# A first attention in three key parts, and butterfly stages multiplied into one matrix ahead of use

### Which function is being tuned?

```python
trans_q = jnp.einsum('bqh,oh->bqo', proj_q, W) + b
att_weights = jnp.einsum('bph,bqh->bpq', proj_p, trans_q)
att_norm = jax.nn.softmax(att_weights, axis=-1)
att_vec = jnp.einsum('bpq,bqh->bph', att_norm, proj_q)
out = jax.nn.relu(jnp.einsum('bph,oh->bpo', att_vec, W) + b)
```

```python
for stage in range(weights.shape[0]):          # 9 stages, s = 1, 2, 4, ... 256
    s = 2 ** stage
    nb = dim // (2 * s)
    yr = y.reshape(*lead, nb, 2, s)
    a, b = yr[..., 0, :], yr[..., 1, :]
    w = weights[stage].reshape(nb, s, 2, 2)
    na = w[..., 0, 0] * a + w[..., 0, 1] * b
    nb2 = w[..., 1, 0] * a + w[..., 1, 1] * b
    y = jnp.stack([na, nb2], axis=-2).reshape(*lead, dim)
```

### What does the change do?

In the first attention the seven blocks are grouped into parts of 2, 2 and 3. Each part has a maximum of its own, exponentials by it and an accumulator of its own in PSUM; the three are put together at the end with a factor for each. Scores use three PSUM banks in place of two.

Of the nine butterfly stages on either side, the seven that stay within a block of 128 become one dense matrix per block. An entry of that matrix is a product of seven weights, one on each stage along the only path between two positions; the host lays these weights out (7 arrays of 128x512 for either side), and GpSimd multiplies them, six products for each side. The two stages that cross blocks are as they were. TensorE has 3 steps for each side in place of 9, placed as 1, 1, 1 and 3 in its program. The state block is not touched.

```diff
+PARTS = [(0, 2), (2, 4), (4, 7)]
...
 FF = 512
 FB = FF // D
 STAGES = 9
-RING = 6
+NEAR = 7
 EPS = 1e-5
 RMS_EPS = 1e-6
...
+        paths = ctxT[:, 0:12 * FF].rearrange("p (i w) -> p i w", w=FF)
+        near_all = kT[:, :, :].rearrange("p g k -> p (g k)")[:, 8 * FF:10 * FF].rearrange("p (i w) -> p i w", w=FF)
+        across = kT[:, :, :].rearrange("p g k -> p (g k)")[:, 0:8 * FF].rearrange("p (i w) -> p i w", w=2 * FF)
 
         x = sb("x", T, D)
...
-        S_BANKS, T_BANKS, F_BANKS = (0, 1), (2, 3), (5, 6)
+        S_BANKS, T_BANKS, F_BANKS = (0, 1, 6), (2, 3), (5, 6)
+        O_BANKS = (4, 4, 5)
         TURN_BANKS, O_BANK = (4, 5, 6), 7
 
...
-        STEPS = [s for k in range(STAGES) for s in (("up", k), ("dn", STAGES - 1 - k))]
-
-        def mats_of(k):
-            return FB if k < STAGES - 2 else 2 * FB
+        STEPS = [("up", 0), ("dn", 0), ("up", 1), ("dn", 1), ("up", 2), ("dn", 2)]
+        ACROSS = {("up", 1): (0, 1), ("up", 2): (1, 2), ("dn", 0): (2, 2), ("dn", 1): (3, 1)}
 
         PIECES = [(0, 2), (2, 4), (4, 5), (5, 7)]
 
...
-            at = 0
+            sp.wait_ge(sem("fill_out"), len(FILLS))
+            sp.dma_start(paths[:, 0:NEAR, :], paths_in[:, 0:NEAR * FF]).then_inc(sem("paths_up"), 16)
+            sp.dma_start(paths[:, NEAR:12, :], paths_in[:, NEAR * FF:12 * FF]).then_inc(sem("paths_dn"), 16)
+            sp.wait_ge(sem("multiplied"), 2)
+            sp.dma_start(paths[:, 1:3, :], paths_in[:, 12 * FF:14 * FF]).then_inc(sem("paths_rest"), 16)
             sp.wait_ge(sem("s1"), DRAINS * PAIRS)
-            for i, (which, k) in enumerate(STEPS):
-                w = mats_of(k) * D
-                if i >= RING:
-                    sp.wait_ge(sem(f"{which}_step"), (i - RING) // 2 + 1)
-                sp.dma_start(bmats[:, i % RING, 0:w], bmats_in[:, at:at + w]).then_inc(sem(f"bmats_in{i % RING}"), 16)
-                at += w
+            for i in (2, 0, 3, 1):
+                sp.dma_start(across[:, i, :], across_in[:, 2 * FF * i:2 * FF * i + 2 * FF]).then_inc(sem(f"across_in{i}"), 16)
             sp.wait_ge(sem("x6"), 1)
             sp.dma_start(out.rearrange("t (h c) -> h t c", h=2), x6[:]).then_inc(sem("stored"), 16)
             sp.wait_ge(sem("stored"), 16)
@@ -319,6 +331,27 @@
...
+            made = [0]
+
+            def times(out_, a, b):
+
+                made[0] += 1
+                pool.tensor_tensor(out_, a, b, ALU.mult).then_inc(sem("multiplied"), 1)
+                pool.wait_ge(sem("multiplied"), made[0])
+
+            pool.wait_ge(sem("paths_up"), 16)
+            for j in range(1, NEAR - 1):
+                times(paths[:, 0], paths[:, 0], paths[:, j])
+            pool.wait_ge(sem("paths_dn"), 16)
+            for j in range(NEAR + 1, 12):
+                times(paths[:, NEAR], paths[:, NEAR], paths[:, j])
+            pool.wait_ge(sem("paths_rest"), 16)
+            times(paths[:, NEAR], paths[:, NEAR], paths[:, 1])
+            pool.wait_ge(sem("s1"), DRAINS * PAIRS)
+            times(near_all[:, 0], paths[:, 0], paths[:, NEAR - 1])
+            times(near_all[:, 1], paths[:, NEAR], paths[:, 2])
             rsqrt("t2")
             pool.wait_ge(sem("normed"), nth("t2"))
             link(pool.tensor_tensor(x7g[:], nm("t2"), wd("ln2_g"), ALU.mult))
...
             for j in range(7):
                 P, w = (D, 512) if j < 6 else (T, D)
-                s = scoresA[0:P, 512 * j:512 * j + w]
-                A(s, s, ACT.Exp, bias=nmax0[0:P], accum_out=lsum[0:P, j:j + 1]).then_inc(sem("exp0"), 1)
+                act.wait_ge(sem("nmax0"), part_of(j) + 1)
+                t = scoresA[0:P, 512 * j:512 * j + w]
+                A(t, t, ACT.Exp, bias=nmax0[0:P, part_of(j):part_of(j) + 1], accum_out=lsum[0:P, j:j + 1]).then_inc(sem("exp0"), 1)
             act.wait_ge(sem("nmaxM"), 1)
             A(w0[:], nmax0[:], ACT.Exp, scale=-1.0, bias=nmaxM[:]).then_inc(sem("w0"), 1)
             fill(2)
@@ -444,19 +473,19 @@
                 if g + 1 < PAIRS and c in (9, 11):
...
+            def score_out(b):
+
+                for j in range(*PARTS[b]):
+                    P, w = (D, 512) if j < 6 else (T, D)
+                    dve.wait_ge(sem("s0"), j + 1)
+                    dve.tensor_scalar(scoresA[0:P, 512 * j:512 * j + w], PS[0:P, S_BANKS[j % 3], 0:w], cp[0:P], None,
+                                      ALU.add, ALU.max, accum_out=cmax[0:P, j:j + 1]).then_inc(sem("s0_out"), 1)
+                dve.wait_ge(sem("s0_out"), PARTS[b][1])
+                dve.wait_ge(sem("constants"), CONSTANTS)
+                dve.tensor_reduce(nmax0[:, b:b + 1], cmax[:, PARTS[b][0]:PARTS[b][1]], X, ALU.max, negate=True).then_inc(sem("nmax0"), 1)
+
+            def weights_out(b):
+
+                for c in range(*PARTS[b]):
+                    w = 512 if c < 6 else D
+                    dve.wait_ge(sem("turned0"), c + 1)
+                    if c >= P_BUFS:
+                        dve.wait_ge(sem("pv0"), c - P_BUFS + 1)
+                    dve.tensor_copy(pT[:, c % P_BUFS, 0:w], PS[:, T_BANKS[c % 2], 0:w]).then_inc(sem("pT0"), 1)
+
+            score_out(0)
+            score_out(1)
+            weights_out(0)
+            score_out(2)
+            dve.wait_ge(sem("nmax0"), len(PARTS))
+            dve.tensor_reduce(nmaxP[:], nmax0[:], X, ALU.min).then_inc(sem("nmaxP"), 1)
+            weights_out(1)
+            dve.wait_ge(sem("nmaxP"), 1)
             dve.wait_ge(sem("nmax_other"), 1)
-            dve.tensor_tensor(nmaxM[:], PS[:, 7, 130:131], nmax0[:], ALU.min).then_inc(sem("nmaxM"), 1)
-            for c in range(7):
-                w = 512 if c < 6 else D
-                dve.wait_ge(sem("turned0"), c + 1)
-                if c >= 3:
-                    dve.wait_ge(sem("pv0"), c - 2)
-                dve.tensor_copy(pT[:, c % 3, 0:w], PS[:, T_BANKS[c % 2], 0:w]).then_inc(sem("pT0"), 1)
-
+            dve.tensor_tensor(nmaxM[:], PS[:, 7, 130:131], nmaxP[:], ALU.min).then_inc(sem("nmaxM"), 1)
+            weights_out(2)
             dve.wait_ge(sem("exp0"), 7)
-            dve.wait_ge(sem("constants"), CONSTANTS)
-            link(dve.reduce_sum(l0[:], lsum[:, 0:7], X))
+            for b, (lo, hi) in enumerate(PARTS):
+                dve.reduce_sum(l0[:, b:b + 1], lsum[:, lo:hi], X).then_inc(sem("l0"), 1)
+            dve.wait_ge(sem("l0"), len(PARTS))
             dve.wait_ge(sem("w0"), 1)
-            dve.tensor_tensor(wl[:], w0[:], l0[:], ALU.mult).then_inc(sem("wl"), 1)
+            link(dve.tensor_tensor(wl[:], w0[:], l0[:], ALU.mult))
+            dve.reduce_sum(l_sum[:], wl[:], X).then_inc(sem("l_sum"), 1)
             dve.wait_ge(sem("l_both"), 1)
             link(dve.reciprocal(rL[:], PS[:, 7, 132:133]))
-            link(dve.tensor_tensor(fac[:], w0[:], rL[:], ALU.mult))
+            link(dve.tensor_scalar(fac[:], w0[:], rL[:], None, ALU.mult))
+            dve.wait_ge(sem("pv0"), PARTS[1][1])
+            link(dve.tensor_scalar(o_sc[:], part_out(0, 0, D), fac[:, 0:1], None, ALU.mult))
+            link(dve.scalar_tensor_tensor(o_xy[:], part_out(1, 0, D), fac[:, 1:2], o_sc[:], ALU.mult, ALU.add))
             dve.wait_ge(sem("pv0"), 7)
-            dve.tensor_scalar(o_sc[:], PS[:, 4, 0:D], fac[:], None, ALU.mult).then_inc(sem("o_sc"), 1)
+            dve.scalar_tensor_tensor(o_sc[:], part_out(2, 0, D), fac[:, 2:3], o_xy[:], ALU.mult, ALU.add).then_inc(sem("o_sc"), 1)
...
-                    i, (which, k) = next(steps)
-                    m, mat = i // 2, bmats[:, i % RING, :]
-                    pe.wait_ge(sem(f"bmats_in{i % RING}"), 16 * (i // RING + 1))
+                    i, (which, m) = next(steps)
+                    if (which, m) in ACROSS:
+                        slot, flip = ACROSS[which, m]
+                        mat = across[:, slot, :]
+                        pe.wait_ge(sem(f"across_in{slot}"), 16)
+                    else:
+                        flip, mat = 0, near_all[:, which == "dn", :]
+                        pe.wait_ge(sem("multiplied"), 12 if which == "dn" else 11)
                     if m == 0:
                         pe.wait_ge(sem("bfly_in"), 16)
                     else:
-                        pe.wait_ge(sem("up_out" if which == "up" else "dn_out"), m)
+                        pe.wait_ge(sem(f"{which}_out"), m)
                     src = (up if which == "up" else dn)[m % 2]
                     for b in range(FB):
                         near = mat[:, D * b:D * b + D]
-                        far = mat[:, FB * D + D * b:FB * D + D * b + D]
-                        other = b ^ (1 << (k - STAGES + 2)) if k >= STAGES - 2 else b
-                        if which == "up" and m == STAGES - 1:
+                        far = mat[:, FB * D + D * b:FB * D + D * b + D] if flip else None
+                        if which == "up" and m == 2:
                             dst = PS[:, 5, D * b:D * b + D]
                             mm(dst, src[:, b, 0:D], near, start=True, stop=False)
```

(158 more changed lines are left out.)

3 lines of the change are left out of this document (removed).

### Where does the old version spend its time?

One profiled execution on the slowest core, in us unless ns is written; L12 is line 12 of the kernel. 1 busy time (PEld: TensorE's weight loads), 2 busy tenths in 40 slices (PEclk: granted clock), 3 DMA queues, 4 the chain that ended last, 5 costly groups with the idle time before them and its releaser, 6 DMA issues.

```text
span 187.1 us, 3494 instructions
## 1 busy us (share of the span) xinstructions
PE 158.6 (85%) x1384; PEld 105.8 (57%) x1384; DVE 104.0 (56%) x246; ACT 86.6 (46%) x173; POOL 23.3 (12%) x36
## 2 busy tenths in 40 slices
PE   0596998999679999879989989999798996999662
PEld 0322776336558832246755745777586893399452
DVE  2146434353632455087787877857632555999820
ACT  2002700331403555767957967898012456653501
POOL 2000000100222200000000000000030400859310
PEclk9999699558978999999999999999969999579855
DMA  4999992000000000000000000390003466032000
GB/s 115 384 405 421 406 268 89 0 2 4 0 0 0 4 2 0 0 4 0 4 0 4 0 0 5 91 352 9 4 20 92 129 173 207 0 108 63 0 0 7
DMA packets 5827, 15.76 MB, mean 84 GB/s; under 512 B 787, under 2 KB 1107, under 8 KB 5812
## 3 DMA queue, kind: packets, MB, share of 16 engines
q1 hardware_dynamic: 5812, 15.55, 24.6%
HBM read 15.51 MB, written 0.03 MB: 83 GB/s over the span
## 4 chain that ended last, share of the span: by engine, by line
PE 62%; DVE 16%; issue 10%; POOL 4%; DMA 3%; ACT 2%; SPq 1%; POOLq 0%; DVEq 0%; ACTq 0%
PE PS L988 8%; PE PS L965 7%; PE PS L815 7%; PE PS L847 6%; PE PS L1003 5%; PE PS L821 5%; PE PS L867 4%; PE PS L889 4%; DMA ctxT<-ctxT_in 3%; POOL scoresA L343 3%; DVE big L625 3%; PE PS L881 2%; DVE ctxT L769 2%; DVE pT L658 2%; DVE ctxT L765 1%
## 5 line engine op out<-in xcount | busy, mean ns | idle before, releaser
L290 POOL TENSOR_TENSOR rstd<-var_eps,half_power 64x1 f32<-64x1 f32 x11 | 6.1, 558 | 133.1 <-DVE var_eps L503 131.9
L625 DVE TENSOR_SCALAR_CACHE_REDUCE scoresA<-PS 128x1024 f32<-128x1024 f32 (+1 forms) x14 | 14.8, 1089 | 10.5 <-PE PS L965 9.5
L441 ACT ACTIVATE pT<-PS 128x512 f32<-128x512 f32 (+1 forms) x26 | 14.0, 542 | 13.3 <-PE PS L988 11.5
L658 DVE COPY pT<-PS 128x512 f32<-128x512 f32 x26 | 17.5, 687 | 4.6 <-PE PS L988 3.0
L625 DVE TENSOR_SCALAR_CACHE_REDUCE big<-PS 128x1024 f32<-128x1024 f32 (+1 forms) x14 | 14.8, 1087 | 7.2 <-PE PS L965 7.2
L1003 PE MATMUL PS<-pT,V 128*32 128x128 f32 x392 | 16.9, 279 | 0.5 <-DVE pT L658 0.3
L369 ACT ACTIVATE kT<-PS,p_second 128x512 f32<-128x512 f32 x12 | 8.2, 687 | 19.2 <-PE PS L815 19.2
L965 PE MATMUL PS<-kT,q_rep 32*128 32x512 f32 x96 | 13.7, 640 | 3.5 <-DVE big L625 2.1
L397 ACT ACTIVATE big<-big,nmax 128x1024 f32<-128x1024 f32 (+1 forms) x14 | 14.5, 1038 | 0.0
L397 ACT ACTIVATE scoresA<-scoresA,nmax 128x1024 f32<-128x1024 f32 (+1 forms) x14 | 14.5, 1034 | 0.0
L988 PEld LDWEIGHTS PS<-p_first,scoresA 128*128 128x128 f32 x98 | 10.5, 140 | 5.6 <-issue 3.1
(11 more groups left out here) (248 smaller groups left out, 270.7 us busy)
## 6 DMA issues: line engine op xcount, KB each, us to landing
kT<-bmats_in SPq DMA_DIRECT2D x14, 256.0 KB, 3.2
big<-ctxN_in SPq DMA_DIRECT2D x6, 512.0 KB, 10.4
ctxT<-ctxT_in SPq DMA_DIRECT2D x4, 512.0 KB, 5.9
kT<-bmats_in SPq DMA_DIRECT2D x4, 512.0 KB, 4.0
p_late<-late_in SPq DMA_DIRECT2D x1, 976.5 KB, 17.2
p_mats<-mats_in SPq DMA_DIRECT2D x1, 899.0 KB, 14.3
ctxT<-ctxT_in SPq DMA_DIRECT2D x3, 256.0 KB, 7.3
p_bfly<-bfly_in SPq DMA_DIRECT2D x1, 514.0 KB, 15.2
```

The source lines that it names most:

```text
L441: A(pT[:, n % P_BUFS, 0:w], PS[:, TURN_BANKS[n % T_BUFS], 0:w], ACT.Copy).then_inc(sem("pT_act"), 1)
L625: dve.tensor_scalar(scores[g % 2][:, lo:hi], banks[:, b:b + hi - lo], 0.0, None, ALU.add, ALU.max, accum_out=cmax1[:, g % 2, j:j + 1]).the ...
L658: dve.tensor_copy(pT[:, n % P_BUFS, 0:w], PS[:, TURN_BANKS[n % T_BUFS], 0:w]).then_inc(sem("pT_dve"), 1)
```

### How fast was the old version?

| | |
|---|---|
| time, median of 3 runs | 188.48 us (187.99 to 189.22) |
| profiled execution, its time | 189.17 us |
| its span | 187.1 us |
| TensorE matmul busy | 158.6 us (85%), 1384 instructions |
| VectorE busy | 104.0 us (56%) |
| ScalarE busy | 86.6 us (46%) |
| GpSimd busy | 23.3 us (12%), 36 instructions |
| moved by DMA | 15.76 MB |
| chain that ended last, by engine | PE 62%, DVE 16%, issue 10%, POOL 4%, DMA 3% |

### Faster or slower?

Run time went down by 3.8%.

| | kernel before | changed kernel |
|---|---|---|
| time, median of 4 runs | 188.43 us (187.99 to 189.22) | 181.9 us (180.48 to 183.89) |
| ratio | | 0.9624, interval 0.9554 to 0.9694 |
| profiled execution, its time | 189.17 us | 183.89 us |
| its span | 187.1 us | 181.6 us |
| TensorE matmul busy | 158.6 us, 1384 instructions | 150.6 us, 1288 instructions |

The change takes 3.8% off. The profiled execution was the slowest of the changed kernel's four. Of the 25 executions of the kernel before on record, 23 took 186.06 to 190.51 us, and two took 183.13 and 183.23 us at a mean granted clock of 0.934. Each time of a kernel here is the median of all executions of its series.

A forecast was written before the change was run, and what follows sets the result against it. It took dependent waits around the two attentions as the path, with TensorE bounding the second attention. First attention 3.4 us plus tail 4.6 us, 8.0 - 1.0 for GpSimd = 7.0 us less, so 181.5 us, range 178.5 to 186.

The forecast's parts named there:

- the butterfly's term: Behind the second attention: fewer TensorE stages between dependent steps, summed over turn, tanh and stages between, 4.6 us less.
- Two chunks of the first attention move among the scores: First attention: two chunks at 1.95 us each leave the path, about 3.9 us, less 0.5 us given back; sum 3.4 us.
- The turn behind the second attention is on time: Behind the second attention: the normalised row's turn waits behind one short stage instead of two, 2.0 us less.
- a lower clock in the tail: Tail: a less busy TensorE might be granted a lower clock; no size of its own, covered by the range.
- The tanh of the state block no longer waits for ScalarE's drains: State block: the tanh, held behind the convolution's end by ScalarE draining stages, starts earlier, 2.1 us less.
- The third term of the tail: Tail: the four stages between the turn and the tanh, counted as 0.5 us less.
- The stages beside the scan bring nothing: During the scan: the stages there are hidden already, so removing them brings nothing.
- GpSimd's twelve products slow VectorE: Second attention: about 21 us of GpSimd multiplications can hurt only through VectorE; 1.0 us charged.
- The rival of the forecast: Second attention: GpSimd holds up VectorE's drains by half, adding 10 us, about 191 us; chance of slower 0.09.

The follow-up runs named there:

- the second trace: The changed kernel with no edit, timed once more beside the kernel before: 181.38 us (180.44 to 182.41), trace span 180.1 us.

### Why was the prediction right, and where it was off?

The change was forecast to bring 7.0 us, to 181.5 us, and it measured 181.9 us, 6.5 us less. The main cause is the first attention in three parts. From the first score to its result, the kernel before took 22.97 us, and 22.52 us with only the butterfly changed (seven stages a side multiplied into one matrix, "the dense butterfly"); the six traces of kernels with the three parts took 19.13 to 19.91 us, on average 3.2 us less. In whole times, the kernel with the parts alone took 184.0 us and the one with the dense butterfly alone 186.32 us, where the kernel before took 188.34 us: 4.3 and 2.0 us less, by medians whose ranges overlap. The total was right in part by luck. By the traces the butterfly's term, 4.6 us in the tail behind the second attention, was forecast 3.0 to 3.5 us too high, the 1.0 us charged for GpSimd was not due, and 1.3 to 1.9 us of the measured gain lie outside the stretches that the change touches.

**Two chunks of the first attention move among the scores, 3.9 us, less 0.5 us for the combination: the sum right, its make-up not.** The two traces of the changed kernel fell by 3.5 and 3.6 us from the first score to the result, against the 3.4 us forecast; with the parts alone it was 19.91 us, 3.1 us less. In the changed kernel the exponentials begin at 12.09 us and TensorE turns chunks from 13.35 us on; in the kernel before the exponentials waited until 17.42 us for the maximum over everything. The 1.95 us for a chunk was a mean over the whole stretch. At the full clock the chunks of the kernel before follow one another every 1.61 us, so two of them are 3.2 us. The rest of that mean was largely the lower clock behind the wait: from 20 to 22 us 0.50 was granted, the first chunk's product with the context took 1.98 us where a later one took 1.03 us, the next turn 1.04 in place of 0.59 us, and the product behind it 1.19 us, 1.6 us in all. All six traces with the parts have 1.00 from 18 to 22 us, so the change also won this back, which the forecast did not name. Against it stand the combination, 1.6 us in place of 0.75 us, so 0.8 us more and not the 0.5 us estimated, and the scores, whose last maximum comes 0.9 us later after the first score since two turns stand among them. The time of the parts alone fell by more than its stretch, 4.3 us; the traces place 0.5 us of the rest in the fills behind (the keys and values of the second attention, made between dependent steps), at a granted clock that also differs between executions of one kernel, and whether the change has a share in that stays open.

**The turn behind the second attention is on time, 2.0 us: right by itself, and given back one step later.** From the second attention's last part to the turn it takes 4.81 and 4.57 us in place of 6.70 us. But the next two products, eight matmul instructions each, took 1.94 us in place of 1.08 and 1.06 us, since the clock granted was 0.50 in place of 1.00, and this costs 5.55 - 3.71 = 1.8 us. It is the missed step: the forecast named a lower clock in the tail as something the range covers and gave it no term. In the trace of the kernel before, the clock came back during the second of the two stages that held up the turn. Two runs show that TensorE's own work there sets the clock. With two stages put back ahead of the turn the first product took 1.08 us and the turn was 2 us late again. With eight matmuls whose result nobody reads set into TensorE's gaps, the first product took 1.08 us and the turn stayed on time. The Trainium skill states in "TensorE: Matmul & The Clock Gate", section "What's actually happening", that the default state is the throttled one, and activity releases it. The traces agree, with 0.50 granted where the stages are gone and 1.00 where work stands in their place.

**The tanh of the state block no longer waits for ScalarE's drains, 2.1 us: mostly missed.** The forecast read only that four stages become one. That one is the first cross-block stage, with 16 matmul instructions, and 14 of them ran below the full clock (a pair took 0.59 to 0.75 us in place of 0.39 us): it ended at 149.15 us while the convolution had ended at 147.86 us, and the tanh began at 149.68 us, 1.8 us late again; in the second trace it was 1.5 us late. In two traces the clock was full at this stage, that of the dense butterfly alone and that with the eight added matmuls. There the tanh began 0.2 us behind the convolution, and the stretch from the feed-forward sum to the gate on the convolution took 8.38 and 8.41 us in place of 11.05 us, the whole of what was forecast for it; in the two traces of the changed kernel it took 10.02 and 9.74 us. What made the clock full there is not shown. Moving this stage beside the scan gave 8.30 us for the stretch, but the small products behind it then ran at the lower clock, one in 1.11 us where the changed kernel took 0.65 us, and the kernel took 182.16 us against 181.38 us: no gain.

**The third term of the tail, 0.5 us for the stages in between: of the right kind, and small.** The turn of the state block's normalised row waited from 148.23 to 149.09 us before, 0.9 us, and 0.05 us after. **The stages beside the scan bring nothing: right**, 23.08 us before and 23.01 us after.

From the second attention's last part to the gate on the convolution it is 6.70 + 3.71 + 11.05 = 21.5 us before and 20.4 and 19.9 us after. So the tail gave 1.1 and 1.6 us in these traces where 4.6 us were forecast, and 1.8 us of the difference is the clock of two products. This size is not firm: with the 18 stages in place and only the first attention changed, the same stretches took 23.2 us, and with the dense butterfly alone 18.5 us. That the tail gave less than forecast in the changed kernel rests on one trace of the kernel before and on the 2.0 us of the dense butterfly alone.

**GpSimd's twelve products slow VectorE, 1.0 us: wrong, nothing.** The second attention took 56.36 us with them and 56.37 us without, and both kinds of VectorE's drains kept their means, 687 and 1222 ns; those that ran beside the first ten products took 0.69 and 1.22 us like the others. The 1.99 us that one operation took beside GpSimd in the state block was no measure for them: that operation has two inputs in SBUF. The drains read PSUM. The Trainium skill has this rule in "SBUF — State Buffer", section "Who interferes with whom": a VectorE instruction with at most one SBUF input, outside the modes that take two ports, does not contend with GpSimd, and one with two SBUF inputs does with a GpSimd instruction that reads SBUF. The traces agree on both sides, with 687 ns unchanged and 1.99 us for the operation of two SBUF inputs, where one of the same kind and size took 0.29 us without GpSimd. The rival of the forecast, 191 us by such a slowdown, did not come. A product was also cheaper than forecast, 1.28 us against 1.72 us; the row that was read for it had VectorE's operations of two SBUF inputs beside it, which may be why.

In the two traces of the changed kernel, 3.5 + 1.1 = 4.6 us and 3.6 + 1.6 = 5.2 us lie where the change acts. The spans fell by 5.5 and 7.0 us; the rest is a first score 0.7 and 0.4 us earlier and fills 0.1 and 1.3 us shorter, on the same code. So 1.3 to 1.9 us of the measured 6.5 us are not explained by the change. Either they are the scatter between executions, or an effect of the earlier start on the clock of the fills; the runs do not decide this. With what these traces show for the tail and for GpSimd, the forecast's own sum would have been 4.5 to 5.0 us and not 7.0 us.

### What carries over to other kernels?

When work is taken away that stands in front of a small, dependent product, ask what else TensorE does just before it: read the granted clock of that window, and charge the product at its lower-clock duration if the removed work was what raised it. The same reading works the other way: where a wait of TensorE goes, the work behind it may also come back to the full clock, here for some 1.6 us. A softmax over several blocks need not wait for the last maximum; parts with a maximum and an accumulator each let the turns begin among the scores, here for 3.5 us with that share of the clock in it. GpSimd's idle time cost nothing to fill while VectorE drained PSUM (56.36 us against 56.37 us), and the same engine at work beside VectorE's operation of two SBUF inputs went with 1.99 us for it in place of 0.29 us.

### What did the runs show of the hardware?

- The second attention, 56 us of dense work on four engines, came out within 0.02 us in eight traces of seven kernels, on different chips. What differs between executions lies where TensorE waits often: the fills between dependent steps took 45.05 to 48.14 us, at a clock of 0.79 to 0.95, and the tail with the same 18 stages 21.5 and 23.2 us.
- In the two traces in which the exponentials wait for the maximum over everything, the clock from 20 to 22 us was 0.50 and 0.54; in the six with three parts it was 1.00.
- In every trace of a changed kernel with one stage ahead of the turn and without added work, the first eight instructions of the feed-forward part took 1.94 us, in four of four. With the 18 stages in place the first product took 1.08 us in both traces, but the second took 1.06 us in one and 1.71 us in the other. So the kernel before stood near the fall as well.
- Eight added matmuls kept the clock at 1.00 from 126 to 136 us and left the time where it was, 181.11 us against 181.38 us.
